# Range vote ahead of the last row tile, and four tiles per VectorE instruction in the general branch

## The diff under test

In the fast part the last tile's reciprocal, the range test and the writing of the flag are moved ahead: the first two before the second late tile's residual (`batch == 2`, as `late` is 4), the flag before the last tile's residual. In the general part one instruction now covers a group of four tiles where it covered one tile (918 to 312 VectorE instructions), with larger tiles in SBUF, and the running maximum keeps four columns that are merged at the end.

```diff
             for batch in range(1, late + 1):
-                if batch < late:
+                if batch < late - 1:
                     fin.dve_rden(dve, NV - late + batch)
+                if batch == late - 2:
+                    fin.dve_rden(dve, NV - 1)
+                    in_range()
+                if batch == late:
+                    dve.wait_ge(voted, 1)
+                    nc.vector.tensor_scalar(m.taken[:], ps_votes[:, 0:1], P - 0.5, None, ALU.is_ge).then_inc(flagged, 1)
                 fin.dve_residual(dve, batch)
                 fin.dve_stats(dve, batch)
                 if batch > 1:
                     fin.dve_scale(dve, batch - 1)
                 fin.dve_variance(dve, batch)
-            in_range()
             fin.dve_scale(dve, late)
-            dve.wait_ge(voted, 1)
-            nc.vector.tensor_scalar(m.taken[:], ps_votes[:, 0:1], P - 0.5, None, ALU.is_ge).then_inc(flagged, 1)
             dve.drain().then_inc(done, 1)
...
-        A = sb("A", [P, 2, 2, ROWS], I32)
+        A = sb("A", [P, 2, GT, ROWS], I32)
-        edge = sb("edge", [P, ROWS])
-        most = sb("most", [P, ROWS])
+        edge = sb("edge", [P, GT, ROWS])
+        most = sb("most", [P, GT, ROWS])
-        E = sb("E", [P, 2, ROWS])
+        E = sb("E", [P, 2, GT, ROWS])
...
-                for k in range(NK):
+                for g in range(NG):
...
-                    link(nc.vector.tensor_scalar(e, s_row[:], m.S[:, k:k + 1], None, ALU.add))
+                    link(nc.vector.tensor_tensor(e, of_rows(s_row[:]), scores_of(g), ALU.add))
                     link(nc.vector.scalar_tensor_tensor(out=e, in0=e, scalar=ALPHA, in1=e, op0=ALU.mult, op1=ALU.max))
 
-                    link(nc.vector.tensor_tensor(e, e, m_row[:], ALU.subtract))
+                    link(nc.vector.tensor_tensor(e, e, of_rows(m_row[:]), ALU.subtract))
                     link(nc.vector.tensor_scalar(e, e, 1.0, None, ALU.min))
```

More of the change, by code:

```diff
@@ L698, in general_part @@
     HALF = c.HALF
-    NP = NK // 2
     ctx = ExitStack()
@@ L730, in general_part, with scores_of, of_rows @@
         x_g = x.rearrange("(g p t) f -> g p t f", p=P, t=GT)
-        adj_g = adjT.rearrange("(g p h t) i -> g h p t i", p=P, h=GT // 2, t=2)
+        adj_g = adjT.rearrange("(g p t) i -> g p t i", p=P, t=GT)
+        def scores_of(g):
+            return m.S[:, GT * g:GT * g + GT].unsqueeze(2).to_broadcast([P, GT, ROWS])
+        def of_rows(row):
+            return row.unsqueeze(1).to_broadcast([P, GT, ROWS])
         def branch(eng, body, in_between=None):
@@ L743, in body @@
             def body():
-                for q in range(2 * NP):
-                    if q >= NP and q % 2 == 0:
-                        g = (q - NP) // 2
+                for q in range(2 * NG):
+                    if q >= NG:
+                        g = q - NG
                         if g >= 2:
@@ L753, in body @@
                         sp.wait_ge(A_used, q - 1)
-                    sp.dma_start(A[:, q % 2], adj_g[q % NP // 2, q % 2]).then_inc(A_loaded[q % 2], 16)
+                    sp.dma_start(A[:, q % 2], adj_g[q % NG]).then_inc(A_loaded[q % 2], 16)
                 fin.on_sync(sp, out)
@@ L767, in body @@
             def body():
-                for k in range(NK):
-                    act.wait_ge(logits, k + 1)
-                    nc.scalar.activation(E[:, k % 2, :], E[:, k % 2, :], ACT.Exp).then_inc(exped, 1)
+                for g in range(NG):
+                    act.wait_ge(logits, g + 1)
+                    nc.scalar.activation(E[:, g % 2], E[:, g % 2], ACT.Exp).then_inc(exped, 1)
                 for v in range(NV + 2):
@@ L796, in body @@
                 link(nc.vector.memset(most[:], -FAR))
[L797 to L803, removed]
+                for g in range(NG):
+                    dve.wait_ge(A_loaded[g % 2], 16 * (g // 2 + 1))
+                    link(nc.vector.tensor_scalar(edge[:], A[:, g % 2], 0.0, 2 * FAR, ALU.not_equal, ALU.mult))
+                    nc.vector.sem_inc(A_used, 1)
+                    link(nc.vector.scalar_tensor_tensor(out=edge[:], in0=edge[:], scalar=-FAR, in1=scores_of(g),
+                                                        op0=ALU.add, op1=ALU.min))
                     link(nc.vector.tensor_tensor(most[:], most[:], edge[:], ALU.max))
+                link(nc.vector.tensor_tensor(most[:, 0:2], most[:, 0:2], most[:, 2:4], ALU.max))
+                link(nc.vector.tensor_tensor(most[:, 0], most[:, 0], most[:, 1], ALU.max))
                 nc.vector.sem_inc(most_ready, 1)
@@ L823, in body, with mask @@
                                                     op0=ALU.mult, op1=ALU.max))
[L825 to L828, removed]
+                def mask(g):
+                    q = NG + g
+                    e = E[:, g % 2]
+                    dve.wait_ge(exped, g + 1)
                     dve.wait_ge(A_loaded[q % 2], 16 * (q // 2 + 1))
-                    link(nc.vector.scalar_tensor_tensor(out=e, in0=A[:, q % 2, k % 2, :], scalar=0.0, in1=e,
+                    link(nc.vector.scalar_tensor_tensor(out=e, in0=A[:, q % 2], scalar=0.0, in1=e,
                                                         op0=ALU.not_equal, op1=ALU.mult))
                     nc.vector.sem_inc(masked, 1)
[L833 to L839, removed]
-                    link(nc.vector.tensor_scalar(e, s_row[:], m.S[:, k:k + 1], None, ALU.add))
+                    nc.vector.sem_inc(A_used, 1)
+                for g in range(NG):
+                    e = E[:, g % 2]
+                    if g >= 2:
+                        dve.wait_ge(multiplied, g - 1)
+                    link(nc.vector.tensor_tensor(e, of_rows(s_row[:]), scores_of(g), ALU.add))
                     link(nc.vector.scalar_tensor_tensor(out=e, in0=e, scalar=ALPHA, in1=e, op0=ALU.mult, op1=ALU.max))
-                    link(nc.vector.tensor_tensor(e, e, m_row[:], ALU.subtract))
+                    link(nc.vector.tensor_tensor(e, e, of_rows(m_row[:]), ALU.subtract))
                     link(nc.vector.tensor_scalar(e, e, 1.0, None, ALU.min))
                     nc.vector.sem_inc(logits, 1)
-                    if k > 0:
-                        mask(k - 1)
-                mask(NK - 1)
+                    if g > 0:
+                        mask(g - 1)
+                mask(NG - 1)
                 for batch, tiles in enumerate(fin.BATCHES):
@@ L868, in body @@
                             pe.wait_ge(max_ready, v - 1)
-                        nc.tensor.transpose(ps_max[v % 2], most[:, bass.ts(v, P)], m.ident[:]).then_inc(max_T, 1)
+                        nc.tensor.transpose(ps_max[v % 2], most[:, 0, bass.ts(v, P)], m.ident[:]).then_inc(max_T, 1)
                     if v > 0:
@@ L874, in body @@
                                          start=True, stop=True).then_inc(m_product, 1)
[L875 to L882, removed]
+                for g in range(NG):
+                    pe.wait_ge(masked, g + 1)
+                    pe.wait_ge(x_loaded[g % 2], 16 * (g // 2 + 1))
+                    for t in range(GT):
+                        for v in range(NV):
+                            last = nc.tensor.matmul(m.acc[:, v, 0:WC], E[:, g % 2, t, bass.ts(v, P)], x1[:, g % 2, t, :],
+                                                    start=(GT * g + t == 0), stop=(GT * g + t == NK - 1))
                     last.then_inc(multiplied, 1)
-                    if t == GT - 1:
-                        pe.wait_ge(multiplied, k + 1)
-                        pe.sem_inc(x_used, 1)
+                    pe.wait_ge(multiplied, g + 1)
+                    pe.sem_inc(x_used, 1)
                 pe.sem_inc(fin.summed, NV)
```

## The program it belongs to

```python
def layer(X, A, W, r):               # X 8192x256, A 8192x8192 of 0/1, W 256x256, r 512x1
    Wh = X @ W.T
    s_i, s_j = Wh @ r[:256, 0], Wh @ r[256:, 0]
    e = s_i[:, None] + s_j[None, :]
    e = jnp.where(e >= 0, e, 0.2 * e)
    e = jnp.where(A == 0, -jnp.inf, e)
    output = softmax(e, axis=1) @ Wh
    return gelu(output, approximate=False)

x = layernorm(x + layer(x, adj, W, r), axis=-1)
```

## Where the time went without the edit

| what | value |
|---|---|
| time, median of 3 | 231.5 us (231.44 to 231.56) |
| the profiled execution's own time | 231.83 us |
| its span, slowest core (core 5) | 230.0 us |
| spans of the eight cores | 227.8 to 230.0 us |
| PE busy | 210.1 us (91%) |
| DVE (VectorE) busy | 206.6 us (90%), 340 instructions |
| ACT (ScalarE) busy | 182.8 us (79%) |
| last link of the chain of waits | DVEq L608, ends at 224.87 us |
| store of one row tile, issue to landing | 1.8 us |

### Its profile

The page is one execution under the profiler, slowest core; times in us unless marked ns, Lnnn a source line. Parts: engine busy times, 40 slices in busy tenths (PEclk is TensorE's granted clock), DMA queues, the critical chain, the costliest instruction groups (busy, mean ns, idle before and its releaser), DMA issues.

```text
span 230.0 us, 4157 instructions; the slowest of 8 cores (227.8 to 230.0 us)
## 1 busy us (share of the span) xinstructions
PE 210.1 (91%) x1622; PEld 201.5 (88%) x1622; DVE 206.6 (90%) x340; ACT 182.8 (79%) x232; POOL 4.4 (2%) x15
## 2 busy tenths in 40 slices
PE   7755878999999999999999999999999999999930
PEld 7415768999999999999999999999999999999920
DVE  0749999999999999999999999999999999975581
ACT  2579999998979797979797979799999794654420
POOL 1000000000000000000000000000000000000230
PEclk9999999999999999999999999999999999999995
DMA  5999995969393939493939484899940000000211
GB/s 116 233 336 374 300 334 228 262 249 331 131 322 119 333 109 280 167 288 161 304 152 262 198 262 197 261 292 363 298 161 0 3 0 0 3 0 1 94 46 54
DMA packets 8936, 43.83 MB, mean 191 GB/s; under 512 B 1104, under 2 KB 2384, under 8 KB 5072
## 3 DMA queue, kind: packets, MB, share of 16 engines
q1 hardware_dynamic: 8768, 43.26, 57.7%
q10 hardware_dynamic: 144, 0.26, 0.3%
HBM read 42.47 MB, written 1.05 MB: 189 GB/s over the span
## 4 chain that ended last, share of the span: by engine, by line
PE 79%; DVE 11%; DMA 5%; ACT 1%; issue 1%; SPq 1%; DVEq 0%
PE acc L649 27%; PE acc L641 24%; PE acc L642 24%; DMA adj_in<-adjT 5%; DVE weights L531 3%; DVE P_lo L540 3%; PE acc L145 2%; DVE products L504 2%; PE acc L138 1%; DVE y L181 1%; DVE Vx_lo L546 1%; DVE stats L165 1%; DVE y L159 0%; ACT gates L371 0%; SPq L329 0%
## 5 line engine op out<-in xcount | busy, mean ns | idle before, releaser
L641 PE MATMUL acc<-Vx_hi,P_hi 128*128 128x258 f32 x512 | 125.2, 284 | 4.7 <-ACT P_hi L402 4.7
L642 PE MATMUL acc<-Vx_lo,P_hi 128*128 128x258 f32 x512 | 124.5, 282 | 0.0
L641 PEld LDWEIGHTS acc<-Vx_hi,P_hi 128*128 128x128 f32 x512 | 96.8, 189 | 5.9 <-issue 4.9
L642 PEld LDWEIGHTS acc<-Vx_lo,P_hi 128*128 128x128 f32 x512 | 96.7, 189 | 0.1
L531 DVE SCALAR_TENSOR_TENSOR weights<-R_row,X,gates 128x1024 f32<-128x1024 f32 (+1 forms) x71 | 80.0, 1189 | 0.4
L402 ACT CAST P_hi<-weights 128x2048 fp32r<-128x2048 f32 (+1 forms) x34 | 61.5, 1809 | 18.2 <-DVE weights L531 18.1
L540 DVE TENSOR_TENSOR P_lo<-weights,P_hi 128x2048 fp32r<-128x2048 f32 (+1 forms) x34 | 74.3, 2185 | 0.0
L649 PE MATMUL acc<-Vx_hi,P_lo 128*128 128x258 f32 x512 | 69.7, 287 | 2.9 <-DVE P_lo L540 2.8
L649 PEld LDWEIGHTS acc<-Vx_hi,P_lo 128*128 128x128 f32 x512 | 64.1, 189 | 5.8 <-DVE P_lo L540 5.4
L371 ACT ACTIVATE gates<-adj_in 128x2048 uint8<-128x2048 int32 (+1 forms) x34 | 61.2, 1807 | 1.5 <-DMA adj_in<-adjT 1.5
L386 ACT ACTIVATE Vx<-x_in,Vx 128x256 f32<-128x256 f32 x56 | 23.8, 498 | 0.0
(11 more groups left out here) (56 smaller groups left out, 69.2 us busy)
## 6 DMA issues: line engine op xcount, KB each, us to landing
adj_in<-adjT SPq DMA_DIRECT2D x30, 1024.0 KB, 10.3
x_in<-x SPq DMA_DIRECT2D x14, 512.0 KB, 5.0
adj_in<-adjT SPq DMA_DIRECT2D x4, 512.0 KB, 13.3
x_res<-x SPq DMA_DIRECT2D x2, 512.0 KB, 6.6
out<-y SPq DMA_DIRECT2D x8, 128.0 KB, 1.8
w_in<-W ACTq DMA_DIRECT2D x1, 256.0 KB, 3.2
wT_in<-WT SPq DMA_DIRECT2D x1, 256.0 KB, 12.6
r_in<-r SPq DMA_DIRECT2D x1, 2.0 KB, 3.0
```

Source lines behind the costliest of these rows:

```text
L641: nc.tensor.matmul(m.acc[:, v, 0:WC], weight, Vx_hi[:, g % WR, place, :], start=(k0 + t == 0), stop=False)
L642: nc.tensor.matmul(m.acc[:, v, 0:WC], weight, Vx_lo[:, g % WR, place, :], start=False, stop=False)
```

## Measured

| | before | after |
|---|---|---|
| time, median of 4 | 231.47 us (231.12 to 231.56) | 229.81 us (229.66 to 229.97) |
| profiled execution's own time | 231.83 us | 229.97 us |
| longest span of the eight cores | 230.0 us | 228.2 us (core 2) |

What follows compares the result with a forecast made beforehand. The prediction took TensorE's flag read and jump, about 4.8 us after the flag, to set the end. An earlier flag would let VectorE end it 1.2 us sooner: 231.5 - 1.2 = 230.3 us, range 228.9 to 231.4.

Steps and rivals of the forecast that it cites:

- The range work was hidden behind GpSimd's power.: VectorE's tail on the slowest core: the last scaling starts right after GpSimd's rstd, so moving the range work starts it no earlier.
- The range test fits the idle stretch ahead of the second late residual.: VectorE: the range work's new place falls into the 1.18 us that VectorE idled before the residual at 219.29 us.
- The forecast 0.1 us of added tail: VectorE's chain: one reciprocal leaves, the flag's 0.14 us enters, about plus 0.1 us on the last store.
- The flag 2.5 us earlier frees TensorE, which set the end.: Block's end: flag at about 222.4 us instead of 224.87, so TensorE arrives near 227.3 us, almost with SyncE at 227.0.
- VectorE's own jump then sets the end, about 1.2 us before TensorE's old time.: Block's end: VectorE arrives about 1.2 us before TensorE, a guess between 0 and 2.5, moving the end by 1.2 us.
- That path is unchanged unless the shorter code helps.: VectorE finishes at 224.8 us and only then reads the flag and jumps; shorter code got no size in the sum.

## Looking back

### Why the prediction was right, and which of its steps missed

The main cause of the measured gain is that the flag is written 2.5 us before VectorE's last scaling ends instead of just after it. TensorE, which needs 4.8 to 5.0 us from the flag to the block's end (flag read, and a jump over its long general part), used to come last: at 229.70 us, where VectorE came at 228.86 us. Now it comes at 226.46 us, and VectorE last, at 227.92 us. That shortened the stretch from the last scaling to the last instruction by 1.06 us in the mean of the cores, and with the reordering alone the longest span fell from 229.0 to 228.15 us. With all of the change kept but the flag written after the last scaling again, the kernel took 230.90 us against 229.81 us. A second cause is that VectorE's never-executed code became 606 instructions shorter, which shortens the time outside the span (an execution's time less its longest span). Filling the changed kernel's VectorE code up to its old length, with nothing else altered, took the time to 231.03 us; with the same done to ScalarE and SyncE it stayed at 229.86 us.

- **"The range work was hidden behind GpSimd's power."** Right, if only just: before, the range test ended at 224.38 us and the power at 224.36 us. With the range test early but the flag late, the time was 230.90 us, the same as with the old order and the new general part (230.85 us), and VectorE idled 0.66 us for GpSimd instead.
- **The range test fits the idle stretch ahead of the second late residual.** Right: the idle time there fell from 1.18 to 0.29 us. The forecast 0.1 us of added tail did not come: 5.10 us from that residual to the last scaling against 5.11 us; the reciprocal that left and the flag that entered cancel.
- **The flag 2.5 us earlier frees TensorE, which set the end.** Right: the flag stands 2.5 us ahead of the last scaling's end, and TensorE comes 1.5 us ahead of VectorE at the block's end.
- **VectorE's own jump then sets the end, about 1.2 us before TensorE's old time.** The mechanism was right. The size was a guess between 0 and 2.5 us, and somewhat large: 0.84 us in the slowest core, 0.5 to 1.2 us over the eight (mean 0.93). With VectorE's general part left out its jump fell from 2.8 to 0.16 us and the kernel took 228.90 us. There SyncE, which waits for the last store, comes last.
- **"That path is unchanged unless the shorter code helps."** This is the step that missed, as it was given no term in the sum. The jump itself was indeed unchanged (2.8 us over 918 or over 312 instructions in the general part), and the way from VectorE's last scaling to the block's end got 0.1 us shorter, as the flag's instruction left it. But the prediction looked for the effect of the code's length only up to the last instruction. Outside the span (time less the longest span) it was 1.8 us in each kernel with the shorter VectorE code, 1.83 to 2.89 us in the executions of before and 2.3 to 3.1 us with the reordering alone. It also hid about a third of what the reordering did: alone it gave 0.6 us of time for 0.85 us of span.

So the predicted 230.3 us against 229.81 us is a term that was a little too large (1.2 for about 1.0 us) and one that was missing (0.2 to 0.6 us: 1.96 and 2.36 us, the medians of before in the two groups of repeated executions, less 1.8 us). That the total came within 0.5 us is in part luck, as the first term was a guess and its excess made up for some of the missing one. Alone, the two halves (the reordering, then the regrouping) gave ratios of 0.9973 and 0.9984, about 0.6 and 0.4 us; their product, 0.9957, is short of the change's 0.9939, but by no more than the intervals leave open. That the halves interact is clearer from the time outside the span: the regrouping took it from 2.4 to 1.8 us in the old order and from 2.6 to 1.8 us in the new one (medians). VectorE's code costs more once VectorE comes last. In the old order VectorE waits 0.8 us for TensorE at the block's end, and an 8 KB instruction packet is moved in that wait (it starts at 229.44 us; the last instruction is at 229.9 us). With the reordering alone such a packet is moved 0.3 us after the last instruction. A fetch of VectorE's next code that was hidden and became exposed could do this, but it is not shown: after the whole change a packet is moved at the same place, and there the time outside the span is 1.8 us.

The long jumps fit a fetch too: in the slowest core of after an 8 KB instruction packet is moved from 226.08 to 226.50 us, behind VectorE's branch at 225.10 us, and VectorE goes on at 227.92 us; with VectorE's general part left out no such packet lies ahead of the last instruction. GpSimd, whose general part is short, jumped in 0.12 us. What fills the 1.4 us from the packet's end no run shows. The Trainium skill, page "Runtime: NRT & Kernel Launch", section "Instruction fetch mechanics", says that a taken branch whose target lies outside the two pages held must fetch its page before it goes on. The trace agrees as far as VectorE's jump took 0.16 us with nothing to skip and 2.8 us with 312 or 918 instructions to skip.

Open: where in the final stretch the old code's length bites, and why it differed between executions of before (1.83 to 2.89 us). The kernel with VectorE's code filled up and the one with the reordering alone have the same number of VectorE instructions, yet 3.0 and 2.6 us outside the span, with the delay at different places. Lengths between 312 and 918 instructions were not tried, so whether the length itself counts, or where a page of code happens to end, isn't settled. TensorE's jump was not taken away in the kernel before.

### What to carry to other kernels

A flag that all engines branch on should be written as early as its inputs allow: what counts is not the time of its arithmetic, which here was hidden, but who has the longest way from the flag to the end. After that the engine that works last should have the least code to jump over; emptying it was worth another 0.9 us here. Compare the time less the longest span as well as the spans: 0.2 to 1.2 us of difference between these kernels lay there, where no view of the span shows it.

### What the runs showed of the hardware

A jump over skipped code took 2.7 to 3.2 us on VectorE, and the flag read with its register work another 1.0 us ahead of the branch. It took 0.1 us on GpSimd, and on ScalarE 0.41 us with 48 more instructions to skip and 0.13 us without. Reading the flag and jumping took TensorE 4.8 to 5.0 us in the slowest cores of the two kernels, and 4.4 to 5.2 us over all their cores. And 606 instructions that never run lengthened an execution by 1.2 us (231.03 us with VectorE's code filled up, against 229.86 us with ScalarE's and SyncE's filled up instead) without lengthening its span.
